# Transposing x on VectorE in 32x32 blocks, and moving the remainder to GpSimd, in a fused graph attention kernel

**Profile.** One profiled execution on the slowest core, in us unless ns is written; L12 is line 12 of the kernel. 1 busy time (PEld: TensorE's weight loads), 2 busy tenths in 40 slices (PEclk: granted clock), 3 DMA queues, 4 the chain that ended last, 5 costly groups with the idle time before them and its releaser, 6 DMA issues.

```text
span 1252.4 us, 29768 instructions
## 1 busy us (share of the span) xinstructions
PE 1220.3 (97%) x9606; PEld 1167.2 (93%) x9606; DVE 825.8 (66%) x2955; ACT 809.8 (65%) x2693; POOL 456.3 (36%) x647
## 2 busy tenths in 40 slices
PE   4999999999999999999999999999999999999995
PEld 3999999999999999999999999999999999999995
DVE  2566666666666676676666666666666666666664
ACT  2666666666666666666666666666666666666663
POOL 1233333333333333333333333333333333333331
PEclk9999999999999999999999999999999999999996
DMA  4011111111111111111111111111111111111100
GB/s 129 21 40 54 39 39 47 45 39 47 44 39 46 46 39 46 46 39 43 49 39 40 52 39 39 52 39 39 52 39 39 52 39 39 52 39 39 47 20 26
DMA packets 58258, 55.24 MB, mean 44 GB/s; under 512 B 23808, under 2 KB 58240, under 8 KB 58240
## 3 DMA queue, kind: packets, MB, share of 16 engines
q1 hardware_dynamic: 58240, 55.01, 14.5%
HBM read 29.82 MB, written 25.17 MB: 44 GB/s over the span
## 4 chain that ended last, share of the span: by engine, by line
PE 97%; DVE 1%; DMA 1%; ACT 0%; SPq 0%; issue 0%; POOLq 0%; ACTq 0%; POOL 0%; DVEq 0%
PE b_ps L421 9%; PE b_ps L420 9%; PE b_ps L422 9%; PE sc_ps L435 9%; PE pc_ps L446 8%; PE o_ps L420 6%; PE o_ps L421 5%; PE o_ps L422 5%; PE a_ps L420 4%; PE a_ps L422 4%; PE c_ps L422 4%; PE c_ps L420 4%; PE pc_ps L420 4%; PE pc_ps L422 4%; PE a_ps L421 4%; PE c_ps L421 4%
## 5 line engine op out<-in xcount | busy, mean ns | idle before, releaser
L299 ACT CAST pt_hi<-pc_ps 128x512 fp32r<-128x512 f32 (+1 forms) x256 | 110.0, 482 | 328.9 <-PE pc_ps L446 328.9
L281 ACT ACTIVATE probs<-neg_scores,neg_max 128x128 f32<-128x128 f32 x768 | 301.7, 397 | 4.2 <-DVE neg_max L350 1.1
L261 POOL TENSOR_TENSOR probs<-probs,prob_inv 128x768 f32<-128x768 f32 x128 | 188.4, 1472 | 311.6 <-DVE prob_inv L400 311.6
L350 DVE CUSTOM_DVE_ANT_0 neg_scores<-sc_ps,edge_bias 128x128 f32<-128x128 f32 x768 | 172.5, 287 | 52.2 <-PE sc_ps L435 52.1
L239 POOL TENSOR_TENSOR x_bf<-x_in,out_bias 128x384 f32<-128x384 f32 x128 | 128.2, 1002 | 180.2 <-DVE resid L363 163.4
L395 DVE TENSOR_TENSOR ctx_lo<-pc_ps,ctx_hi 64x384 fp32r<-64x384 f32 x256 | 142.1, 555 | 44.8 <-ACT ctx_hi L311 43.1
L389 DVE TENSOR_SCALAR normed<-resid,mean_var,rstd 128x384 f32<-128x384 f32 x128 | 61.4, 480 | 138.2 <-POOL rstd L255 138.2
L281 ACT ACTIVATION_READ_ACCUMULATOR probs<-neg_scores,neg_max 128x1 f32 x768 | 146.5, 191 | 0.0
L420 PE MATMUL b_ps<-wv_hi,xt_hi 128*128 128x384 f32 x384 | 141.2, 368 | 0.0
L420 PE MATMUL o_ps<-wf_hi,ctx_hi 128*128 128x384 f32 x384 | 131.2, 342 | 4.4 <-DVE ctx_lo L395 4.4
L421 PE MATMUL o_ps<-wf_hi,ctx_lo 128*128 128x384 f32 x384 | 130.9, 341 | 0.0
(11 more groups left out here) (89 smaller groups left out, 3493.0 us busy)
## 6 DMA issues: line engine op xcount, KB each, us to landing
x_in<-in_x_dram SPq DMA_DIRECT2D x128, 192.0 KB, 2.4
out_dram<-normed SPq DMA_DIRECT2D x128, 192.0 KB, 1.9
adj_in<-in_adj_dram SPq DMA_DIRECT2D x128, 16.0 KB, 2.0
stage_q<-in_L_gnn_Wq_dram SPq DMA_DIRECT2D x1, 576.0 KB, 3.9
stage_k<-in_L_gnn_Wk_dram SPq DMA_DIRECT2D x1, 576.0 KB, 5.0
stage_v<-in_L_gnn_Wv_dram SPq DMA_DIRECT2D x1, 576.0 KB, 6.8
stage_f<-in_L_gnn_Wf_dram SPq DMA_DIRECT2D x1, 576.0 KB, 8.1
bf_row<-in_L_gnn_bf_dram SPq DMA_DIRECT2D x1, 192.0 KB, 6.5
```

The source lines that it names most:

```text
L261: nc.gpsimd.tensor_tensor(p, p, r, ALU.mult).then_inc(probs_done, 1)
L281: last = nc.scalar.activation(probs[:, s.half(0), cols], neg_scores[:, cols], ACT.Exp, scale=-1.0, bias=neg_max[:, s.half(0), h:h + 1], ac ...
L350: last = nc.vector.tensor_tensor_reduce(out=neg_scores[:, cols], in0=sc_ps[:, here], in1=edge_bias[:, s.half(0), :], scale=-1.0, scalar=FL ...
```

**Starting point.**

| | before |
|---|---|
| time, median of 3 | 1252.68 us |
| profiled execution, its time | 1254.57 us |
| profiled execution, its span | 1252.4 us |
| granted TensorE clock, mean | 0.992 |
| TensorE matmul busy | 1220.3 us (97%) |
| VectorE busy | 825.8 us (66%) |
| ScalarE busy | 809.8 us (65%) |
| GpSimd busy | 456.3 us (36%) |
| DMA moved | 55.24 MB, mean 44 GB/s |
| chain that ended last | PE 97%, DVE 1%, DMA 1% |

**Computes.**

```python
q = heads(x @ Wq + bq); k = heads(x @ Wk + bk); v = heads(x @ Wv + bv)   # x: 128 x 128 x 384
scores = einsum('bhqd,bhkd->bhqk', q, k) / sqrt(64)
probs = softmax(scores + where(adj, 0, -9e15)[:, None])
ctx = einsum('bhqk,bhkd->bhqd', probs, v)
out = layernorm(x + (ctx @ Wf + bf), eps=1e-5)
```

**Change tried.** A second load of each x goes to `x_quads`, in four pieces of 32 partitions, so that partition 32a+r holds feature quarter a of the tokens r, 32+r, 64+r and 96+r. One VectorE transpose, which turns each 32x32 block by itself, makes from it the transposed x in SBUF (`xt_full`). Its features stand in another order over partitions and chunks, and the weights Wq, Wk and Wv are loaded in the same order. TensorE's three transposes leave the slot. The VectorE transpose stands between the masked maxima and `pt_lo`. ScalarE makes `xt_hi` from SBUF and no longer from PSUM. `xt_lo` goes from VectorE to the end of GpSimd's slot.

```diff
 sync (loads)
+            def x_quads_load(graph, j):
+                for quad in range(QUADS):
+                    sp.dma_start(x_quads[quad * QUAD:(quad + 1) * QUAD, j],
+                                 x[graph].rearrange("(i r) (quad f) -> quad r i f", i=QUADS, quad=QUADS)[quad],
+                                 ).then_inc(x_quads_loaded[j], 16)
...
                     if s.after(-1):
+                        long_met(sp, s, x_quads_loaded[jx], 64)
+                        sp.wait_ge(xt_done, s.at(2))
+                    x_quads_load(s.at(5), jx)
+                    if s.after(-1):
                         long_met(sp, s, x_loaded[jx], 16)
-                        sp.wait_ge(xt_done, s.at(2))
...
 gpsimd, last in the slot
+                if s.has(4):
+                    pool.wait_ge(xt_hi_done, s.at(5))
+                    cols = slice(s.half(0) * TOK, (s.half(0) + 1) * TOK)
+                    nc.gpsimd.tensor_tensor(xt_lo[:, s.parity(0), :, cols],
+                                            xt_full[:, s.half(0)],
+                                            xt_hi[:, s.parity(0), :, cols].bitcast(F32),
+                                            ALU.subtract).then_inc(xt_lo_done, 1)
...
 scalar
                     act.wait_ge(xt_done, s.at(5))
+                    if s.after(0):
+                        act.wait_ge(v_done, s.at(1))
                     nc.scalar.copy(xt_hi[:, s.parity(0), :, s.half(0) * TOK:(s.half(0) + 1) * TOK],
-                                   a_ps[:, 0:HID].rearrange("p (c t) -> p c t", c=CH)).then_inc(xt_hi_done, 1)
+                                   xt_full[:, s.half(0)]).then_inc(xt_hi_done, 1)
...
 vector, between the masked maxima and pt_lo
+                if s.has(4):
+                    long_met(dve, s, ident_made, 1)
+                    dve.wait_ge(x_quads_loaded[s.j], s.turn(4, RING, 64))
+                    if s.after(-2):
+                        dve.wait_ge(xt_hi_done, s.at(3))
+                        dve.wait_ge(xt_lo_done, s.at(3))
+                    nc.vector.transpose(xt_full[:, s.half(0)].rearrange("p c (i r) -> p i c r", i=QUADS),
+                                        x_quads[:, s.j].rearrange("p i (c k) -> p i c k", c=CH)).then_inc(xt_done, 1)
...
 vector, after the reciprocal
-                if s.has(4):
-                    dve.wait_ge(xt_hi_done, s.at(5))
-                    cols = slice(s.half(0) * TOK, (s.half(0) + 1) * TOK)
-                    nc.vector.tensor_tensor(xt_lo[:, s.parity(0), :, cols],
-                                            a_ps[:, 0:HID].rearrange("p (c t) -> p c t", c=CH),
-                                            xt_hi[:, s.parity(0), :, cols].bitcast(F32),
-                                            ALU.subtract).then_inc(xt_lo_done, 1)
...
 tensor, between q/k chunk 2 and the values
-                for c in range(CH):
-                    cols = slice(c * 128, (c + 1) * 128)
-                    last = nc.tensor.transpose(a_ps[:, cols], x_in[:, s.j, cols], ident[:])
-                last.then_inc(xt_done, 1)
```

More of the change, by code:

```diff
@@ L25 @@
 CH = HID // 128
+QUADS = 4
+QUAD = TOK // QUADS
+QF = HID // QUADS
 GROUP = 2
@@ L45, in at, with turn @@
         return self.n + d if self.near is None else self.near[self.j + d]
-    def turn(self, d, ring):
+    def turn(self, d, ring, step=16):
         if self.turns is None:
-            return 16 * ((self.n + d) // ring) + 16
-        return self.turns[ring, (self.j + d) // ring]
+            return step * ((self.n + d) // ring) + step
+        return self.turns[ring, (self.j + d) // ring, step]
     def has(self, d):
@@ L80, in slots @@
         counts = {d: engine.snap(base + d) for d in near}
-        dma = {(ring, k): engine.snap(base * (16 // ring) + (16 * k + 16)) for ring, k in turns}
+        dma = {(ring, k, step): engine.snap(base * (step // ring) + step * (k + 1)) for ring, k, step in turns}
         for j in range(RING):
@@ L118, in build @@
         x_in = sb("x_in", [TOK, RING, HID])
+        x_quads = sb("x_quads", [128, RING, QUADS, QF])
+        xt_full = sb("xt_full", [128, 2, CH, TOK])
         x_bf = sb("x_bf", [TOK, RING, HID])
@@ L165, in build @@
         adj_loaded = [sem(f"adj_loaded{j}") for j in range(RING)]
+        x_quads_loaded = [sem(f"x_quads_loaded{j}") for j in range(RING)]
         stored = [sem(f"stored{j}") for j in range(2)]
@@ L170, in build @@
         qk_done = [sem(f"qk_done{c}") for c in range(CH)]
-        ctx_done, proj_done, xt_done, v_done = sem("ctx_done"), sem("proj_done"), sem("xt_done"), sem("v_done")
+        ctx_done, proj_done, v_done = sem("ctx_done"), sem("proj_done"), sem("v_done")
         exp_done = sem("exp_done")
@@ L179, in build @@
         pt_lo_done = [sem(f"pt_lo_done{i}") for i in range(2)]
+        xt_done = sem("xt_done")
         ctx_lo_done, xt_lo_done, v_lo_done = sem("ctx_lo_done"), sem("xt_lo_done"), sem("v_lo_done")
@@ L193, in _ @@
         def _(sp):
-            for w, W in (("q", Wq), ("k", Wk), ("v", Wv), ("f", Wf)):
-                sp.dma_start(stage[w][:], W.rearrange("(c p) n -> p c n", p=128)).then_inc(w_loaded[w], 16)
+            def x_quads_load(graph, j):
[3 more added lines that the diff above has]
+                                 ).then_inc(x_quads_loaded[j], 16)
+            for w, W in (("q", Wq), ("k", Wk), ("v", Wv)):
+                for quad in range(QUADS):
+                    sp.dma_start(stage[w][quad * QUAD:(quad + 1) * QUAD],
+                                 W.rearrange("(quad c k) n -> quad k c n", quad=QUADS, c=CH)[quad],
+                                 ).then_inc(w_loaded[w], 16)
+            sp.dma_start(stage["f"][:], Wf.rearrange("(c p) n -> p c n", p=128)).then_inc(w_loaded["f"], 16)
             for w, b in (("q", bq), ("k", bk), ("v", bv)):
@@ L261, in slot @@
                     nc.gpsimd.tensor_tensor(p, p, r, ALU.mult).then_inc(probs_done, 1)
-            slots(pool, slot, near=range(-1, 6), turns=((RING, 0), (RING, 1)))
+                if s.has(4):
[5 more added lines that the diff above has]
+                                            ALU.subtract).then_inc(xt_lo_done, 1)
+            slots(pool, slot, near=range(-1, 9), turns=((RING, 0, 16), (RING, 1, 16)))
         @block.scalar
@@ L271, in _ @@
                 else:
-                    act.wait_ge(w_loaded[w], 16)
+                    act.wait_ge(w_loaded[w], 16 if w == "f" else 64)
                 nc.scalar.copy(w_hi[w][:], stage[w][:]).then_inc(w_hi_made, 1)
@@ L329, in _ @@
             pc3 = pc_ps[:, 0:CH * 256].rearrange("p (c n) -> p c n", c=CH)
-            dve.wait_ge(w_loaded["q"], 16)
+            dve.wait_ge(w_loaded["q"], 64)
             nc.vector.tensor_scalar(stage["q"][:], stage["q"][:], 0.125, None, ALU.mult).then_inc(q_scaled, 1)
@@ L411, in slot @@
                                             v_hi[:, s.half(1), :].bitcast(F32), ALU.subtract).then_inc(v_lo_done, 1)
-            slots(dve, slot, near=range(-1, 9), turns=((2, -2), (2, -1)))
+            slots(dve, slot, near=range(-1, 9), turns=((2, -2, 16), (2, -1, 16), (RING, 1, 64)))
         @block.tensor
@@ L456, in qk_products @@
                         pe.wait_ge(xt_lo_done, s.at(4))
-                    else:
+                    if s.after(-1):
                         pe.wait_ge(qk_made[0], s.at(2))
@@ L528, in slot @@
                     qk_products(s, 2)
-                if s.has(4):
-                    transposed_x(s)
                 if s.has(1):
@@ L534, in slot @@
                     projection(s)
-            slots(pe, slot, near=range(-1, 8), turns=((RING, 1),))
+            slots(pe, slot, near=range(-1, 8))
 _INS = ["x", "adj"] + [f"L0_gnn_{n}" for n in ("Wq", "bq", "Wk", "bk", "Wv", "bv", "Wf", "bf")]
```

**Predicted.** TensorE, 97% of the chain, was taken as the bound: about 0.32 us a slot saved against a context about 0.42 us later gave +0.10 us a slot, about 12 us, so 1264 us (range 1240 to 1286 us).

**Outcome.** The kernel needs nearly the same time, 0.42% more.

| | before | after |
|---|---|---|
| time, median of 6 runs each | 1252.73 us | 1258.55 us |
| ratio to before, 95% interval | | 1.0042 (1.003 to 1.0055) |
| span of the profiled execution | 1252.4 us | 1256.9 us |
| TensorE matmul busy | 1220.3 us | 1206.9 us |
| GpSimd busy | 456.3 us | 579.9 us |

The kernel became slower by 0.4%, between 5 and 6 us. From the page of the kernel after: the first line, the chain by engine, and two groups (line, engine, operation, count, busy us and mean ns, then the idle time of the engine just before them and its releaser).

A forecast was written before the change was run, and what follows sets the result against it.

The forecast's parts named there:

- The saving: TensorE between q/k chunk and values: without three transposes 0.30 us instead of 0.62, saving about 0.32 us a slot.
- The transpose's own time: VectorE ahead of pt_lo: transposing 384 columns a partition takes 0.46 to 0.52 us, judged from normed's 0.48 us.
- The wait before the context: TensorE's context starts about 0.42 us later after the scores: 0.3 us beyond slack, 0.12 us release and weight load.
- The net: Wait less saving over the whole slot: +0.10 us a slot, about 12 us in all.
- Off the path: GpSimd's xt_lo, about 1.0 us at the slot's end, VectorE's freed 0.56 us and the second load change nothing.
- The forecast of the other side: VectorE transpose behind the maxima costs about 0.35 us, TensorE waits 0.2 us against 0.32 saved: 1238 us, chance faster 0.22.

**Why the prediction had the direction right and the size wrong.**

**Main cause.** Taking three transposes off TensorE saves 0.33 us a slot, and the VectorE transpose, put ahead of pt_lo, makes TensorE wait for almost exactly as much. With the transpose moved behind the mean and variance, and all else as changed, the kernel took 1215.1 us against 1255.3 us of the kernel before on the same chip (ratio 0.968). With the transpose alone added at the changed kernel's place, the kernel before took 1295.5 us (ratio 1.033). Minus 40 and plus 40 us: in the change they cancel, and a few microseconds are left, about 2 us in the loop and, in the profile, 3 us in the start.

**The saving: right.** The prediction took 0.32 us a slot from the gap around the transposes on TensorE, 0.62 us before less 0.30 us without them. The gap measured 0.30 us after, and with the wait gone a slot went from 9.420 to 9.086 us, 0.334 us less (means of 25 slots).

**The transpose's own time: right.** It was put at 0.46 to 0.52 us from a VectorE operation of as many columns, `normed`, with 0.48 us. In the trace it starts at 603.65 and pt_lo at 604.15, a step of 0.50 us. The Trainium skill, in "Vector Engine (DVE) Microarchitecture Reference", section "The reshape front-end and per-opcode configuration", says of the transpose array that it is "Pipelined to sustain one element per cycle per lane". The trace agrees so far as it shows a step close to that of a plain operation: 384 columns took 0.57 us, and the residual's addition of 384 columns 0.56 us.

**The wait before the context: the step that failed.** The prediction said that the context would come 0.42 us later: 0.3 us by which the transpose exceeds the slack of 0.19 us, and 0.12 us, for which it gave no row, for the release and a weight load that nothing hides. Measured is 0.34 us (3.94 us from the scores to the context, not 3.60), in four terms: +0.50 for the transpose, -0.04 because the two pt_lo instructions took 0.98 and not 1.02 us, -0.19 of slack, +0.07 for the release. There was no charge for the weight load: from the context's first load to its second matmul pass 0.23 us with the wait (605.20 to 605.43), and also without it (610.20 to 610.43 in the kernel before). So the 0.12 us were nearly twice what the trace shows, 0.07 us for the release alone, and the shorter pt_lo was no term at all.

**The net: a small difference of two large terms.** 0.42 - 0.32 gave +0.10 us a slot and 12 us in all. Over 25 slots each, the wait cost 0.350 us (9.436 us with the transpose ahead of pt_lo, 9.086 us with it moved) and the saving was 0.334 us: +0.016 us a slot, about 2 us in all. Errors of 0.07 us in the one term and 0.01 us in the other took away five sixths of the loop's forecast. The direction was not safe either: 0.02 us more on the other side, and the loop would have been faster.

**The start: left out.** The prediction had no term for it, and in the profile 3.0 of the 4.5 us between the two spans lie there: the first scores went from 35.1 to 38.1 us. Two things were found.

- Wq, Wk and Wv are loaded in twelve DMA issues where there were three (lines that the diff of the change, printed in part, leaves out). Each takes SyncE about 0.46 us, and the bias loads stand behind them in its queue, so the first bias instruction went from 11.26 to 14.01 us. With the twelve weight loads alone, in the kernel before, the scores began at 37.9 us. That kernel's timed runs were slower by 0.11% (0.02 to 0.20%), about 1.3 us.
- In the changed kernel part of the 2.75 us was made good: the first q/k product started at 24.21 us and not 22.40, 1.8 us later. But ahead of the first scores, TensorE then waited 2.03 us for `xt_lo` (before: 1.20 us), and half a microsecond later its granted clock fell from 2.4 to 1.2 GHz for 3.2 us, which cost 1.4 us. The kernel with the moved transpose had the same wait of 2.03 us and the same fall; the kernel before and the two built from it waited 1.20 us there and kept the full clock. That the longer wait brings the fall is likely from this, but no run was made to show it.

How much of the 3.0 us the timed difference holds remains open. Two of the changed kernel's six timed runs show a mean granted clock of 0.992 and took 1256.7 and 1257.2 us; the four at 0.988 or 0.989 took 1258.4 to 1259.7 us. The kernel before shows no such order, and why the clock differs from run to run is not shown.

**Off the path: right in the loop, not in the start.** The prediction put `xt_lo` on GpSimd and the second load at nothing. `xt_lo` took 1.00 us at the end of its slot, and the second load raised the traffic from 44 to 64 GB/s; with both of them in place a slot still came down to 9.09 us. Nobody needs GpSimd's result until the next slot's first chunk, whose first weights the changed kernel loads 0.76 us after it is done. In the start TensorE waited for it, as said above.

**The forecast of the other side: half of it held.** It took the VectorE transpose to cost about 0.35 us, TensorE to resume at once after the wait, and the time to be 1238 us. TensorE did resume at once, but the transpose's step was 0.50 us. What lifts the wait is the place: the transpose needs only to be done by the end of the slot, and VectorE has 1.16 us of idle time in a slot between the variance and `normed`, of which the kernel with the moved transpose left 0.41 us.

The Trainium skill, "VectorE: DVE Perf Modes", section "The three transpose paths", gives VectorE's transpose as one of 32x32 blocks only, into SBUF, and TensorE's as the full one, into PSUM. This case agrees on both: before, three TensorE instructions of 128x128 wrote the transposed x to PSUM bank `a_ps`; after, one VectorE instruction writes `xt_full` in SBUF, as 48 blocks by its shape of 128x384, and the order between the blocks had to come from loads in quadrant order, which are 512 issues of 48 KB more.

**What to carry to other kernels.**

When work moves off the bounding engine, look for the first instruction of that engine that waits for the receiving one, measure the slack in front of it, and put the moved work behind it, not ahead: here the same instruction cost 0.34 us a slot at one place and nothing at another. Where a forecast is the difference of two terms of like size, give each term its own measured row and say how far the sign depends on them. Count the one-time loads too: nine more DMA issues ahead of the biases moved the first scores of the kernel before by 2.8 us in its profile, and its timed runs by 1.3 us.

**What the runs showed that was not expected.**

- A wait for another engine can stand in the profile as "issue": the 0.27 us before the context in 121 slots has no releaser, yet it ends 0.07 us behind pt_lo's end, and it was gone when the transpose was moved.
- TensorE resumed at its usual pace after such a wait: 0.23 us from the first weight load to the second matmul, as without one, and in the loop (100 to 1100 us) the granted clock was 1.00 in both kernels.
- The granted clock fell once more in the start, and never in the loop: 1.4 us of the changed kernel's later start are TensorE at 1.2 GHz for 3.2 us, shortly after a wait of 2.03 us.
- The two pt_lo instructions took 0.98 us behind the transpose and 1.02 us behind the masked maxima, in all four timelines. Why was not tried.
